# Two transformer layers on one core: the shared block's products placed two at a time between the attention's items

**Trace summary.** How to read it: one execution, slowest core, us unless ns; L and a number is a source line. 1 busy time by engine, 2 the same in 40 slices (tenths; PEclk the granted TensorE clock), 3 DMA queues, 4 the chain that set the end, 5 groups by cost and what they waited for, 6 DMA issues and landing times.

```text
span 333.5 us, 4912 instructions
## 1 busy us (share of the span) xinstructions
PE 317.5 (95%) x1646; PEld 189.5 (57%) x1646; DVE 223.9 (67%) x489; ACT 161.4 (48%) x299; POOL 66.9 (20%) x90
## 2 busy tenths in 40 slices
PE   8889999999999999999999999999999999999990
PEld 8655564455555545465455456546654677665650
DVE  3978968695566667868976772129899666454972
ACT  1794457566768455544384455532406622233230
POOL 5009633700030000000000002200321441116132
PEclk9999999999999999999999999999999999999997
DMA  7910073091280650400000005106944896034721
GB/s 221 422 41 0 0 151 108 4 221 37 65 192 3 130 129 9 118 2 2 0 3 1 0 2 206 48 2 249 375 166 115 317 428 264 16 129 145 249 92 36
DMA packets 19867, 39.19 MB, mean 118 GB/s; under 512 B 1698, under 2 KB 15235, under 8 KB 18688
## 3 DMA queue, kind: packets, MB, share of 16 engines
q1 hardware_dynamic: 18448, 35.69, 33.6%
q0 software_dynamic: 1392, 3.15, 2.7%
HBM read 34.02 MB, written 15.22 MB: 148 GB/s over the span
## 4 chain that ended last, share of the span: by engine, by line
PE 83%; DVE 11%; issue 2%; DMA 1%; ACT 1%; POOL 0%; SPq 0%; DVEq 0%; POOLq 0%
PE ps L1816 10%; PE ps L1759 9%; PE ps L1727 9%; PE ps L1829 8%; PE ps L1749 8%; PE ps L1871 6%; PE ps L1887 6%; PE ps L1899 6%; PE ps L1628 4%; PE ps L1564 3%; DVE nmax L1292 3%; PE ps L1661 3%; PE ps L1936 2%; PE ps L1607 2%; PE ps L1861 1%
## 5 line engine op out<-in xcount | busy, mean ns | idle before, releaser
L1292 DVE TENSOR_REDUCE nmax<-ps 128x1 f32<-128x512 f32 x128 | 85.2, 687 | 36.4 <-PE ps L1727 35.3
L1019 ACT ACTIVATE shared<-ps 128x512 f32<-128x512 f32 x128 | 73.8, 594 | 43.1 <-PE ps L1749 42.1
L1727 PE MATMUL ps<-experts 96*128 96x512 bf16 x128 | 47.8, 384 | 2.4 <-DVE experts L1299 1.1
L1749 PE MATMUL ps<-experts 99*128 99x512 bf16 x128 | 48.3, 383 | 0.0
L1829 PE MATMUL ps<-shared,experts 128*128 128x256 f32 x128 | 37.7, 386 | 0.2 <-DVE gated L1337 0.2
L1759 PE MATMUL ps<-shared,experts 128*32 128x512 f32 x256 | 34.1, 605 | 0.3 <-ACT shared L1019 0.3
L1727 PEld LDWEIGHTS ps<-experts 96*128 96x128 bf16 x128 | 12.4, 98 | 37.4 <-DVE nmax L1292 20.3
L1829 PEld LDWEIGHTS ps<-shared,experts 128*128 128x128 f32 x128 | 23.2, 191 | 8.7 <-issue 2.5
L1027 ACT ACTIVATE experts<-ps 96x1024 bf16<-96x1024 bf16 x18 | 18.3, 1021 | 9.8 <-PE ps L1661 9.6
L1628 PE MATMUL ps<-late_weights,xnT 128*128 128x512 f32 (+1 forms) x64 | 22.5, 492 | 0.4 <-DVE shared L1199 0.4
L1871 PE MATMUL ps<-experts,shared 128*128 x88 | 21.0, 382 | 0.8 <-ACT shared L1094 0.8
(11 more groups left out here) (236 smaller groups left out, 541.1 us busy)
## 6 DMA issues: line engine op xcount, KB each, us to landing
experts<-in_experts SPq DMA_DIRECT2D x8, 1536.0 KB, 12.0
slot_rows<-in_empty SPq DMA_DIRECT2D x4, 2080.0 KB, 11.5
shared<-in_wgu SPq DMA_DIRECT2D x2, 1024.0 KB, 9.1
shared<-in_wdn SPq DMA_DIRECT2D x1, 1024.0 KB, 11.4
expert_results<-in_empty SPq DMA_DIRECT2D x1, 1024.0 KB, 6.9
token_rows<-x SPq DMA_DIRECT2D x1, 1024.0 KB, 15.4
token_rows<-gx SPq DMA_DIRECT2D x1, 1024.0 KB, 4.5
shared<-expert_results SPq DMA_DIRECT2D x4, 256.0 KB, 5.6
```

Of the source, the lines that this page charges most:

```text
L1019: nc.scalar.activation(probs[:, n % 2, hh, :], ps[:, 2 + hh % 2, :], ACT.Exp, scale=float(HD) ** -0.5).then_inc(s["exp_done"], 1)
L1292: nc.vector.tensor_reduce(nmax[:, 4 * t + hh:4 * t + hh + 1], ps[:, m % 2, :], AX, ALU.max, negate=True).then_inc(s["max_done"], 1)
L1727: nc.tensor.matmul(ps[:, m % 2, :], qs[0:KS, b, GR * g + hh, P * t:P * t + P], ks[0:KS, b, g, :], start=True, stop=True).then_inc(s["score ...
L1749: nc.tensor.matmul(ps[:, 2 + hh % 2, :], ks[0:KM, b, g, P * t:P * t + P], qs[0:KM, b, GR * g + hh, :], start=True, stop=True).then_inc(s[" ...
```

**Starting point.**

- time, median of 3: 336.7 us (336.23 to 338.54)
- profiled execution: time, span: 335.74 us, 333.5 us
- TensorE busy: 317.5 us, 95%
- VectorE busy: 223.9 us, 67%
- ScalarE busy: 161.4 us, 48%
- chain that ended last: TensorE 83%, VectorE 11%
- mean granted clock of TensorE: 0.993

**Computes.**

```python
x = L0_attn_hidden_states                       # [2, 512, 256]
xn = _layernorm(x)
s = _L0_attn_ref(xn, Wq, Wk, Wv, Wo)            # softmax attention with rope
g = _silu(_L0_ffn_ref(xn, w_gate_up, w_down))
x = x + s * g
xn = _layernorm(x)
s = _L1_attn_ref(xn, ...)                       # linear attention
g = _silu(_L1_ffn_ref(xn, router, experts...))  # 8 routed experts
x = x + s * g

def _L0_ffn_ref(h_shard, w_gate_up, w_down):
    gate_up = jnp.einsum('bsh,oh->bso', h_shard, w_gate_up)
    gate, up = jnp.split(gate_up, 2, axis=-1)
    h = jax.nn.silu(gate) * up
    return jnp.einsum('bsi,hi->bsh', h, w_down)
```

**Patch.** In `put`, where one entry of `fill` was placed for each turn of the loop, two are placed when the next entry's last index is even (the first half of a gate or an up result; an even down product) and one when it is odd. The conditions of the loop, the entries and their order among themselves stay. The entries placed outside `put`, ahead of the first step and behind the last, are not touched.

```diff
         while fill and (spent < pace - SLACK or spent < pace + AHEAD and clock.start(item) > clock.now["pe"] + 0.1
                         and clock.start(fill[0]) < clock.start(item) - 0.1):
-            clock.run(fill[0])
-            emit()
+            for _ in range(2 - fill[0][2] % 2):
+                clock.run(fill[0])
+                emit()
         clock.run(item)
         plan.append(item)
```

**After the run.** Run time stayed within half a per cent, down by 0.41%.

The kernel takes 335.41 us (median of 19 runs, 334.67 to 336.51) against 336.54 us before (median of 19 runs here too): a ratio of 0.9959, 95% interval 0.9945 to 0.9974, that is 1.1 us or 0.4% faster. The profiled execution took 335.29 us, its span 333.0 us.

A forecast was written before the change was run, and what follows sets the result against it. The prediction took TensorE to bound the kernel from roughly 36 to 215 us. Products saved nothing; moved gaps brought gains and losses of about 1 us each, net -0.5 us, with the tail unchanged: 336.2 us, range 332.8 to 339.4.

The forecast's parts named there:

- TensorE bounds the stretch, and no product is added or removed.: Roughly 36 to 215 us: TensorE is busy 134.16 of 135 us from 80 us on, VectorE and ScalarE have slack.
- Changing between bf16 and f32 products costs nothing that pairing could save.: TensorE products: three gate products take 0.69 us alone or joined; down products 0.43 us alone, 0.86 us for two.
- Pairs move the gaps about, gains and losses of about 1 us each, net 0.5 us.: Attention on TensorE: a gate pair fills 1.38 us, but two attention items then stand together; net -0.5 us.
- The estimate of some 7 us of gaps in all: TensorE gaps between products: some 4 us from 75 to 215 us, and perhaps 3 us more before 75 us.
- VectorE's two passes on an up result would stand back to back and hold up the scores, to 340 us.: Two 0.69 us passes ahead of maxima; scores wait 0.3 us more for some twelve results; slower by over 1%: 0.19.
- The tail stays.: Behind the attention, to the kernel's end: the time was expected to stay unchanged.

**Why the prediction was right, and which step of it missed.**

The prediction named 336.2 us, a gain of 0.5 us, within 332.8 to 339.4 us and most likely no difference over 1%; measured were 335.41 us, a gain of 1.1 us (0.4%). The main cause: TensorE, which sets the pace of the attention, makes the same products with less idle time between them. From the first prob to the last values product it takes 173.6 us instead of 175.2 us; products and values groups add up to the same in both (153.37 and 15.15 us), and by this account 0.81 of the 1.6 us are second passes of down products that no longer start late, 0.54 are fewer waits, and 0.26 are small delays at gate and up products. (A down product is f32 and runs in two passes, each with a weight load of some 190 ns. Behind a long product both loads are hidden; behind a group of short ones the second comes too late. A wait is any other single distance of starts more than 0.045 us over the usual one.)

- *TensorE bounds the stretch, and no product is added or removed.* Right: busy 134.16 of 135 us from 80 to 215 us before, and the same sum of products after.
- *Changing between bf16 and f32 products costs nothing that pairing could save.* This step missed, by little for the gates and by more for the down products. Read to 0.01 us, three products cost 0.69 us alone and joined; over the whole stretch what gate and up products take over their usual distance is 0.86 us where they stand in 42 separate groups, 0.60 us in 23, and 1.11 us in 45 where the pairs were parted again, 0.02 to 0.03 us for each group. And a down product alone was priced behind a score only, 0.43 us. Behind short transposes it took 0.49 us, and behind values groups and the like its second pass came 0.32 instead of 0.215 us after the first: twelve late second passes, 0.92 us in all, of which the new order leaves one. So a term that the prediction put at nothing was worth 0.81 + 0.26 us in this account, more than the whole gain that it forecast.
- *Pairs move the gaps about, gains and losses of about 1 us each, net 0.5 us.* The mechanism was right, and the net of the waits came out as forecast, from 3.80 to 3.26 us; but more moved than was said: item by item, waits of 2.7 us closed or shrank and 2.2 us opened or grew. Closed, for example, were 0.5 us behind a lone gate half where a score had waited for VectorE; opened were 0.5 us more ahead of the last values group (0.82 instead of 0.32). That the net met the forecast is partly luck, as the next point shows. (The estimate of some 7 us of gaps in all was near: 6.7 us stand over the sum of products and values groups.)
- *These terms are no independent savings.* With down products alone moved from behind transposes, nothing joined, 0.71 us of late passes went and 0.45 us came back as waits, 0.40 of it at one place, where ScalarE's copy of the transposes came later; the median span went from 334.1 to 333.9 us. With the new order and its pairs parted, the late passes stayed away and the waits rose from 3.26 to 5.24 us; the median span was 335.0 us, against 333.0 us with the pairs joined. So neither the place of the down products nor the fewer changes of type carries the gain by itself: an order with joined pairs leaves late passes and waits of 3.37 us together, where before had 4.72 us, moved products alone 4.46 us and parted pairs 5.35 us.
- *VectorE's two passes on an up result would stand back to back and hold up the scores, to 340 us.* The first half came: the two passes follow each other directly for nine of the 16 results, against five before. The second did not: three waits of scores behind a gate or up half, 0.10 to 0.50 us, are gone, and the longest that are left, four of 0.29 us against two before, stand where three scores follow with only probs between.
- *The tail stays.* From the last values product to the end the profiled execution of the new kernel took 0.9 us longer than that of the old one, 0.5 us of it in one wait for ScalarE among the experts. The old kernel's was the shortest tail of all six profiled executions, the other five lie within 0.4 us of each other; and its span, 333.5 us, is 0.6 us below its median of 334.1 us, where that of the new one, 333.0 us, is on its median. This speaks for an execution of the old kernel that was short by chance, and not for an effect of the change; no run settles it.

**What to carry to other kernels.**

Where one engine is full, read the distance from start to start and price each product by what stands ahead of it: an f32 product with a long weight load belongs behind a long product and not behind a group of short ones (0.43 against 0.49 us here). Before paying for such a repair alone, look at what waits for the displaced work: here new waits took back 0.45 of 0.71 us. Where fillers stand between items with two buffers each, try them in longer blocks: here two at a time left 3.26 us of waits, one at a time 3.80. And try the whole of a reordering too: gate and up halves in pairs alone left the median span 0.15 us longer, with the down products in pairs as well it was 1.1 us shorter.

**What the runs showed of the hardware.**

TensorE's clock can fall in the middle of a full stretch. In three of the six profiled executions (pairs parted, gate and up in pairs only, down in pairs only) it fell to half, 1.2 instead of 2.4 GHz, for 3.41 us and rose again, each time within 1.3 us behind the same work: the second layer's logits, twenty f32 products of 8 columns each in the trace. TensorE counts as busy throughout. The kernel with parted pairs, timeline and then stretches of 2 us (clock in the third column from the right):

```profile
177.96 1.85 PE L1705 MATMUL ps<-router,xnT 128*128 128x8 f32 x16
179.66 0.59 PE L1708 MATMUL ps<-router,cst 128*128 128x8 f32 x4
180.11 0.85 PE L1772 MATMUL ps<-experts 99*128 99x512 bf16 x2
```

```profile
178.00:180.00 2.00, 2.00 (x21) 2.00 (x19) 1.77 (x6) 0.54 (x1) 0.00 (x0) 1.00 0.00 0
180.00:182.00 2.00, 2.00 (x11) 0.77 (x10) 0.57 (x1) 1.40 (x5) 0.22 (x1) 0.58 0.00 0
182.00:184.00 2.00, 2.00 (x9) 0.20 (x8) 0.12 (x1) 1.08 (x2) 0.00 (x0) 0.57 0.01 2
184.00:186.00 2.00, 1.87 (x12) 1.07 (x9) 1.56 (x3) 1.09 (x2) 0.00 (x0) 1.00 0.01 4
```

By the account of distances it cost 1.5 to 1.6 us of the stretch, more than the 1.1 us that the change gained. The same products stand in the profiled executions of the other three kernels without a fall, so that they are its cause is not shown. The Trainium skill, page "TensorE: Matmul & The Clock Gate", section "What's actually happening", tells of a gate that sets this clock by how busy the engine has been, and of the same two levels; the traces agree on the levels, and here the engine is shown as busy 2.00 of 2.00 us ahead of the fall.
